# One program per engine across the two halves of a decoder kernel, in place of two blocks with a barrier

### What does this kernel compute?

```python
def reference(x, ctx, mask, ...):
    # layer 0
    x = x + L0_attn(layernorm(x))            # qkv, clip, norms of q and k, ALiBi, causal softmax, Wout
    x = x + L0_xattn(layernorm(x), ctx)      # rmsnorm of q and k, softmax over 128 context rows, o_proj
    x = x + L0_ffn(layernorm(x))             # W_base, softmax gates over 8 experts of rank 16, threshold
    # layer 1
    x = x + L1_attn(layernorm(x))            # grouped heads, causal softmax, Wo
    x = x + L1_xattn(layernorm(x), ctx)      # Wq, bq, Wk, bk, softmax, values are ctx itself
    x = x + softplus(scale) * (layernorm(x) @ sign)
```

### What was edited?

Both blocks become one: each engine goes from its last step of the first half straight to its first step of the second. The order of the steps on each engine is the same; the steps of the cross-attention's drain from slot 14 on are written at the head of the second half's lists. Semaphores are no longer cleared: the second half takes those of the first half over, and every wait counts on from the value that the first half left (a `Signal` holds the semaphore and that base; it is 0 in the first half). In place of the barrier there are single waits at the seam. As the first half's keys and values are still read while the second half begins, its buffers lie elsewhere: the key halves (k_hi, k_lo) in `big` in place of `small`, the expert rows in `small`, and so on. The steps themselves are as they were.

```diff
+class Signal:
+    def __init__(self, sem, base=0):
+        self.sem, self.base = sem, base
+    def at(self, count):
+        return self.sem, count + self.base
...
+    def again(self, name):
+        if self.spent:
+            old, total = self.spent.pop()
+            return Signal(self.alive[old].sem, total)
+        return self.sem("late_" + name)
...
+class Seam:
+    def queries_done(self, eng):
+        eng.wait_ge(*self.A.full[0].at(TURNS))
+    def outs_done(self, eng):
+        eng.wait_ge(*self.A.full[1].at(TURNS))
+    def query_bank_free(self, eng):
+        eng.wait_ge(*self.A.free[0].at(TURNS + 1))
+    def x_whole(self, eng, b):
+        eng.wait_ge(*self.A.free[1].at(TURNS - NB + b + 2))
...
-        slots(NKV // 2 - 1, LAG, n_slots + LAG, n_slots)
+        slots(NKV // 2 - 1, LAG, DRAIN, n_slots)
+        last[name] = lambda what, s: step(what, s, NKV // 2 - 1, (NKV // 2 - 1) * n_slots + s)
...
 class Experts:
...
-        k_hi, k_lo, *lay = carve(chip.small, [(CH * NB * P, F16), (CH * NB * P, F16)] + [
+        k_hi, k_lo = chip.big[:, 8192:10240].bitcast(F16), chip.big[:, 12288:14336].bitcast(F16)
+        lay = carve(chip.small[:, 4096:], [
...
         if what == "small_load":
+            sp.wait_ge(*self.seam.q_lo.at(TURNS))
...
                 if n == 0:
+                    self.seam.query_bank_free(pe)
-                    pe.wait_ge(self.lxk_lo_dve, 1)
-                    pe.wait_ge(self.lxk_lo_pool, 1)
+                    pe.wait_ge(*self.lxk_lo_dve.at(1))
+                    pe.wait_ge(*self.lxk_lo_pool.at(1))
...
         if what == "lxk_hi":
             if n == 0:
-                act.wait_ge(chip.staged[0], self.before[0])
+                self.seam.queries_done(act)
+                act.wait_ge(*chip.staged[0].at(self.before[0]))
...
         if what == "lxq_hi":
             if n == 0:
+                self.seam.outs_done(act)
...
         if what == "in_stats":
+            self.seam.x_whole(dve, n)
             self.rows_in.stats(dve, n)
...
 def decoder(nc, io):
     with ExitStack() as ctx:
         chip = Chip(nc, ctx, io)
-        run(chip, lambda sem: first_half(chip, sem))
-        for i in range(2):
-            chip.n_staged[i] += 64 * 2 * (NKV // 2)
-        run(chip, lambda sem: second_half(chip, sem))
+        with chip.begin():
+            first = first_half(chip, chip.sem)
+            run(chip, [first, second_half(chip, chip.again, first.signals)])
```

More of the change, by code:

```diff
@@ L80, in credit @@
         for s in self.free:
[L81 removed]
+            eng.sem_inc(s.sem, 1)
     def use(self, k, it=0, per=0):
@@ L327, in after @@
     if not isinstance(count, int) or count > 0:
-        eng.wait_ge(signal, count)
+        eng.wait_ge(*signal.at(count))
 def steps_of(text):
@@ L438, in scalar @@
             if n == 0:
-                act.wait_ge(chip.staged[b % 2], 16 * (b // 2 + 1))
+                act.wait_ge(*chip.staged[b % 2].at(16 * (b // 2 + 1)))
             full, hi, _ = self.pieces(b, n)
-            nc.scalar.activation(hi, full, ACT.Copy).then_inc(self.mat_hi, 1)
+            nc.scalar.activation(hi, full, ACT.Copy).then_inc(self.mat_hi.sem, 1)
         if what == "row_hi":
-            act.wait_ge(self.turned, b + 1)
-            nc.scalar.activation(chip.rows(0, b), self.bank(b)[:], ACT.Copy).then_inc(self.hi, 1)
+            act.wait_ge(*self.turned.at(b + 1))
+            nc.scalar.activation(chip.rows(0, b), self.bank(b)[:], ACT.Copy).then_inc(self.hi.sem, 1)
         if what == "ctx_hi":
             at = slice(b * D, (b + 1) * D)
-            act.wait_ge(self.ctx_in[b * 2 // NB], 16)
-            nc.scalar.activation(chip.cT[0][:, at], self.cstage[:, at], ACT.Copy).then_inc(self.ctx_hi, 1)
+            act.wait_ge(*self.ctx_in[b * 2 // NB].at(16))
+            nc.scalar.activation(chip.cT[0][:, at], self.cstage[:, at], ACT.Copy).then_inc(self.ctx_hi.sem, 1)
     def vector(self, dve, what, n, b):
@@ L494, in self_attention @@
     else:
[L495 to L498, removed]
+        phl, pT = carve(chip.small, [(4096, F16), (4096, F16)])
+        qs, ks, qT, kT, ck = carve(chip.big[:, LATE:8192], [
+            (2048, F16), (512, F16), (2048, F16), (512, F16), (2 * P, F32)])
+        prob = chip.big[:, 10240:12288]
+        cq, o, ohl, oT = carve(chip.big[:, 14336:], [(512, F32), (512, F32), (1024, F16), (1024, F16)])
+        assert L1_OUT.start == 14336 + 512
     nmax, rinv, qst, qmv, qve, qrs, v_hi, v_lo, causal, ident = carve(chip.small if first else chip.z, [
@@ L743, in step @@
                                    lambda half, c: v_aug[half][:, kv * 17:(kv + 1) * 17], 1)
-                last.then_inc(pv_done, 1)
+                last.then_inc(pv_done.sem, 1)
             if what == "p_turn":
-                pe.wait_ge(exped, b * NG + (n + 1))
+                pe.wait_ge(*exped.at(b * NG + (n + 1)))
                 bank_free(pe, n, b)
@@ L772, in step @@
                 if n == CH - 1:
-                    last.then_inc(out_done, 1)
+                    last.then_inc(out_done.sem, 1)
         return schedule(nc.tensor, "tensor", step)
@@ L910, in step @@
                 nc.vector.tensor_copy(parts(quarter(qs, n))[:, :, :, 0, :],
[L911 removed]
+                                      full.unsqueeze(2).to_broadcast([P, 16, 2, HD])).then_inc(q_hi.sem, 1)
             if what == "k_hi":
[L913 removed]
+                dve.wait_ge(*k_taken.at(b + 1))
                 if begins(b):
[L915 removed]
+                    dve.wait_ge(*prepared.at(4))
                 after(dve, k_turned[0], b * 16)
@@ L971, in rms_stats @@
                                               op0=ALU.mult, op1=ALU.add, accum_out=ss[:, i:i + 1])
-    last.then_inc(chain, 1)
-    dve.wait_ge(chain, k + 1)
+    last.then_inc(chain.sem, 1)
+    dve.wait_ge(*chain.at(k + 1))
     return nc.vector.tensor_scalar(eps_out, ss, 1.0 / P, EPS, ALU.mult, ALU.add)
@@ L1138, in step @@
-                nc.gpsimd.tensor_tensor(lo, full, hi, ALU.subtract).then_inc(self.x_done, 1)
+                pool.wait_ge(*self.x_hi.at(CH * b + m + 1))
+                nc.gpsimd.tensor_tensor(lo, full, hi, ALU.subtract).then_inc(self.x_done.sem, 1)
             if what == "key_root":
-                pool.wait_ge(self.var, b * 2 + (m + 1))
+                pool.wait_ge(*self.var.at(b * 2 + (m + 1)))
                 after(pool, self.scaled, b * 2 + (m - 1))
-                nc.gpsimd.tensor_tensor(self.rk[m], self.ve[m], self.chip.mhalf[:, 0:GH], ALU.pow).then_inc(self.root, 1)
+                nc.gpsimd.tensor_tensor(self.rk[m], self.ve[m], self.chip.mhalf[:, 0:GH], ALU.pow).then_inc(self.root.sem, 1)
@@ L1192, in step @@
                 if m == 0:
-                    act.wait_ge(self.chip.staged[b], self.staged[b])
-                    act.wait_ge(layer.signals["k_taken"], NB)
+                    act.wait_ge(*self.chip.staged[b].at(self.staged[b]))
+                    act.wait_ge(*layer.signals["k_taken"].at(NB))
                 full, hi, _ = self.pieces(self.v_slots[b], b, m)
-                nc.scalar.activation(hi, full, ACT.Copy).then_inc(self.w_hi, 1)
+                nc.scalar.activation(hi, full, ACT.Copy).then_inc(self.w_hi.sem, 1)
@@ L1197, in step @@
             if what == "query_weight_hi":
                 if m == 0:
-                    act.wait_ge(self.chip.staged[b], self.staged[b] + 16)
-                    act.wait_ge(layer.signals["v_done" if b == 0 else "out_done"], NB)
+                    act.wait_ge(*self.chip.staged[b].at(self.staged[b] + 16))
+                    act.wait_ge(*layer.signals["v_done" if b == 0 else "out_done"].at(NB))
                 full, hi, _ = self.pieces(self.x_slots[b], b, m)
-                nc.scalar.activation(hi, full, ACT.Copy).then_inc(self.x_hi, 1)
+                nc.scalar.activation(hi, full, ACT.Copy).then_inc(self.x_hi.sem, 1)
@@ L1281, with __init__, out_bank_free, score_bank_free @@
 LAG = 6
+DRAIN = 14
+TURNS = 2 * NB * (NKV // 2)
+class Seam:
+    def __init__(self, last, A, S, O, q_lo):
+        self.last, self.A, self.S, self.O, self.q_lo = last, A, S, O, q_lo
+    def queries_done(self, eng):
[4 more added lines that the diff above has]
+        eng.wait_ge(*self.A.free[0].at(TURNS + 1))
+    def out_bank_free(self, eng):
+        eng.wait_ge(*self.A.free[1].at(TURNS + 1))
+    def x_whole(self, eng, b):
+        eng.wait_ge(*self.A.free[1].at(TURNS - NB + b + 2))
+    def score_bank_free(self, eng, i):
+        eng.wait_ge(*self.S.free[i].at(TURNS // 2 + 1))
+    def value_bank_free(self, eng, i):
+        eng.wait_ge(*self.O.free[i].at(TURNS // 2 + 1))
 def cross_attention(chip, sem, layer, even, odd):
@@ L1300, in cross_attention @@
     PARTS = NB // 2
+    last = {}
     def turned(t, s):
@@ L1309, in cross_attention @@
     O = Ring("O", chip.psum[6:8], sem)
-    qf_ready, squares, var, root, qn_ready, q_hi, q_lo, q_turned = (
-        sem(f"cross_{n}") for n in ("qf_ready", "squares", "var", "root", "qn_ready", "q_hi", "q_lo", "q_turned"))
```

(220 more changed lines are left out.)

935 lines of the change are left out of this document (487 added, 448 removed), and 3 rows, old and new, of the table SPENT.

### What does the profiler show before the change?

One profiled execution on the slowest core, in us unless ns is written; L12 is line 12 of the kernel. 1 busy time (PEld: TensorE's weight loads), 2 busy tenths in 40 slices (PEclk: granted clock), 3 DMA queues, 4 the chain that ended last, 5 costly groups with the idle time before them and its releaser, 6 DMA issues. The chain is left out here.

```text
span 965.0 us, 21225 instructions
## 1 busy us (share of the span) xinstructions
PE 899.9 (93%) x6504; PEld 465.1 (48%) x6504; DVE 781.6 (81%) x2090; ACT 636.2 (66%) x1787; POOL 662.4 (69%) x689
## 2 busy tenths in 40 slices
PE   4899999799999999999999999999769999999978
PEld 2355554344444554555555555545325555555543
DVE  6897887558867899899999999999658877677685
ACT  3788889644555676667766776676524588898561
POOL 5788888777775766766676676666338787675674
PEclk9899998799999999999999999999989997999999
DMA  9899999986555766665556556556526598987665
GB/s 358 177 175 164 180 173 184 177 175 122 97 87 133 126 135 113 120 129 112 124 124 127 107 125 130 112 119 131 110 64 155 132 149 148 152 154 130 116 159 144
DMA packets 384303, 136.32 MB, mean 141 GB/s; under 512 B 369760, under 2 KB 370400, under 8 KB 381792
## 3 DMA queue, kind: packets, MB, share of 16 engines
q1 hardware_dynamic: 384224, 135.39, 70.0%
HBM read 42.01 MB, written 2.10 MB: 46 GB/s over the span
## 5 line engine op out<-in xcount | busy, mean ns | idle before, releaser
L157 PE MATMUL bank<-w_hi,hT 128*128 128x512 f16 (+2 forms) x1024 | 320.0, 374 | 6.4 <-DVE hT L467 2.7
L157 PE MATMUL bank<-w_lo,hT 128*128 128x512 bf16 (+2 forms) x512 | 189.9, 373 | 0.0
L157 PE MATMUL bank<-w_hi,small 128*128 128x512 f16 x512 | 162.8, 379 | 7.8 <-DVE small L1567 7.8
L157 PEld LDWEIGHTS bank<-w_hi,hT 128*128 128x128 f16 (+1 forms) x1024 | 101.1, 100 | 109.9 <-issue 17.0
L1393 POOL TENSOR_TENSOR small<-small,mhalf 128x4 f32<-128x4 f32 x64 | 64.8, 1013 | 128.0 <-DVE small L974 128.0
L661 POOL TENSOR_TENSOR big<-big 128x512 f16<-128x512 f32 x96 | 111.4, 1169 | 27.0 <-DVE big L940 13.8
L1494 ACT ACTIVATE small<-small 128x128 f32<-128x128 f32 x256 | 98.7, 389 | 0.7 <-DVE small L1555 0.7
L157 PE MATMUL bank<-w_lo,small 128*128 128x512 bf16 x256 | 97.0, 379 | 0.0
L157 PE MATMUL bank<-small,big 128*128 128x17 f16 (+2 forms) x960 | 77.5, 213 | 9.4 <-DMA big<-big 6.5
L1409 POOL TENSOR_TENSOR w_lo<-stage,w_hi 128x512 bf16<-128x512 f32 x64 | 84.8, 1324 | 0.4 <-ACT w_hi L1530 0.4
L823 ACT ACTIVATE big<-bank,small 128x128 f32<-128x128 f32 x256 | 72.4, 381 | 17.3 <-DVE small L929 16.7
(11 more groups left out here) (210 smaller groups left out, 2110.0 us busy)
## 6 DMA issues: line engine op xcount, KB each, us to landing
stage<-in_weights SPq DMA_DIRECT2D x16, 1024.0 KB, 6.5
stage<-in_weights SPq DMA_DIRECT2D x64, 256.0 KB, 2.8
big<-big SPq DMA_TRANSPOSE x168, 3.3
small<-in_ctxT SPq DMA_DIRECT2D x2, 1024.0 KB, 12.0
big<-in_ctx SPq DMA_DIRECT2D x2, 1024.0 KB, 5.5
out<-x SPq DMA_DIRECT2D x8, 256.0 KB, 2.5
big<-in_vectors SPq DMA_DIRECT2D x5, 256.0 KB, 11.1
x<-in_x SPq DMA_DIRECT2D x2, 512.0 KB, 7.0
```

Source lines behind the costliest of these rows:

```text
L157: last = nc.tensor.matmul(out, lhs(a, c), rhs(b, c), start=start and n == 0, stop=stop and n == 3 * chunks - 1)
```

### How long did it take before?

| | before |
|---|---|
| median time of 3 runs | 960.87 us (960.7 to 962.9) |
| profiled execution, span | 965.0 us |
| PE busy | 899.9 us (93%) |
| DVE busy | 781.6 us (81%) |
| POOL busy | 662.4 us (69%) |
| ACT busy | 636.2 us (66%) |
| PE busy in the slice of 24 us around 710 us | 6 tenths |
| PE busy in the slices from 434 to 700 us | 9 tenths or more in each |

### Did it help?

The kernel needs nearly the same time, 0.4% more.

| | before | after |
|---|---|---|
| median time of 20 runs | 962.63 us (959.47 to 966.04) | 967.35 us (963.49 to 969.58) |
| ratio after / before | | 1.004, 95% interval 1.0028 to 1.0053 |
| profiled execution, span | 965.0 us | 965.3 us |
| its own time | | 967.03 us |
| PE busy | 899.9 us | 899.2 us |

What follows compares the result with a forecast made beforehand. Nothing is full at the seam, where a chain of engines behind the meeting bounds the time; the second half is nearly full on TensorE. 960.9 less 3.9 gives 957.0 us, between 954.0 and 960.0.

Steps and rivals of the forecast that it cites:

- The gain at the seam: Where the first half meets the second: removing the meeting of all engines saves 3.9 us, most of it kept afterwards.
- first key product: TensorE's first work of the second half: starts at about 712.4 us instead of 716.16, 3.8 us earlier.
- the layer norm: Behind the seam: first scaling 3.2 us earlier, 3 to 4.5 us for the whole chain to the first transposes.
- the 3.9 us of the sum: Whole kernel: the total saving, taken from 960.9 us to give 957.0 us.
- a worse alignment of the transposes and VectorE with GpSimd: Second half, behind the seam: some of the gain may be lost this way; no size given.
- the seam's own waits are met earlier: At the seam: the waits there cost nothing, as their conditions are already met; no size given.
- the slow start: TensorE behind the seam: shorter idle time may also spare it, but the layer norm ends last there; no size given.
- The rival named: Cross-attention loop: base-plus-count waits cost instructions, lengthening it 2%, some 5 us, to about 962 us; 0.08 for slower.
- TensorE's full stretch: Cross-attention loop: said to be full from 434 to 700 us, the stretch that the rival would lengthen.
- the starting time: Whole kernel before the change: 960.9 us, from which the forecast subtracts its gain.

### Why was the prediction wrong?

The forecast was 957.0 us, 3.9 us less than before, with a chance of 0.08 for slower; the kernel took 967.35 us against 962.63 us. The gain at the seam is there, 3.2 us in the two traces. What outweighs it is one wait that the change adds 170 us behind the seam, ahead of a product on TensorE: TensorE stands idle for 4.70 us, and with the slower matmuls behind it the loss is 5.35 us. This cause is read from the two traces and the code; no run takes the wait away, so it is not shown by an experiment.

**The gain at the seam was right in mechanism and near in size.** The prediction had TensorE start its first key product 3.8 us earlier, since ScalarE and GpSimd would prepare the weights under the drain and VectorE would end last. The traces show 3.85 us: from 6.78 to 2.93 us behind the start of the last VectorE step of the first half (TensorE's own idle time fell from 6.81 to 2.97 us), and the wait that ends it is now for VectorE's low half, as forecast. For the layer norm it had 3 to 4.5 us; at 732 us, behind the first transposes, 3.2 us are left, 0.7 us less than the 3.9 us of the sum.

**The second half keeps that gain until 875 us.** Matmul by matmul the changed kernel's lead moves only from 5.48 us at 732 us to 5.23 us at 875 us. So the loss that the prediction did name for this part, a worse alignment of the transposes and VectorE with GpSimd, is 0.25 us.

**The step that failed: waits other than the seam's were put at nothing.** The prediction kept most of the gain, since the second half has the same order of steps and "the seam's own waits are met earlier". At the seam that held: the first key product is released by the weights' low half and by no wait of the seam. But no wait of the change was looked for anywhere else. The cut diff ahead of the prediction leaves out that the change also adds two waits to TensorE's g products, which form a matrix for the last cross-attention, 170 us behind the seam:

```diff
+                if what == "g" and n == 0:
+                    pe.wait_ge(*self.k_taken.at(NB))
+                if what == "g" and n == 1:
+                    pe.wait_ge(*self.p_taken.at(3 * (NB - 1)))
```

Ahead of the first, at 871.74 us, TensorE has no idle time. By the other the second g product waits until `p_taken`, counted from its base, stands at 3 x 7 = 21. On the chip TensorE then stood idle for 4.70 us, and that wait ended when VectorE's low half of the probabilities (a 128x512 subtraction of 0.68 us from PSUM) ended at 880.78 us. This is the only idle time of TensorE that the trace lists between 875 and 890 us in the changed kernel. The product's other wait for VectorE is old and asks for the low halves of the eight key products (a count of 8). It doesn't ask for the low half of the first g product (the ninth), which ended at 880.18 us.

The count is one too high for what it protects. The second g product writes the PSUM bank `psum[5]`. `p_taken` counts the reads of the banks through which TensorE turns the probabilities of groups 1, 4 and 7 of each sequence; groups 1 and 7 use `psum[4]`, group 4 uses `psum[5]`. The 21st read is that of group 7 of the seventh sequence, on `psum[4]`; the last read of `psum[5]` is the 20th. TensorE's own list has the value product of group 4 before the second g product, and that product already waits for the 20th. So a count of 20 is met by the order of TensorE's own list, which fits the kernel before running this place with no wait and no idle time.

**Why one count costs 4.7 us.** TensorE's list puts the transpose of group 7 only three steps ahead of the second g product, at 875.25 us, and VectorE's list puts nearly all of its pending work ahead of the read: two maxima, the reciprocal and product for the attention output, one cast, three steps of statistics and the low half of the first g product, nine in all. It begins the first of them at 876.25 us, once the scores are there, and the read at 880.10 us. In the kernel before, TensorE had gone on: its second g product ran from 881.38 us while VectorE was still at the maxima that start at 881.48 us, and the read came at 885.33 us, 4 us behind the product that now waits for it. The lists were kept as they are; a wait that ties two of their places together made an order that was good into one with a hole.

**The clock adds to it.** Behind the idle time the granted clock is 0.66 over five microseconds, so part of it at the lower level of 1.2 GHz, and the twelve matmuls of the product take 4.37 us (880.92 to 885.29) where they took 2.77 (881.38 to 884.15). That is 1.60 us more. The offset (the start of a matmul in the trace of after less that of the same one in the trace of before) goes from -5.23 to -0.46 us over the idle time and to +1.14 us over the product, 6.4 us in all, of which a microsecond comes back by 889 us; the kernel before had short waits of TensorE for transfers there, 0.5 us in all, which the changed one has not. So the offset changes by 5.35 us. The Trainium skill, "TensorE: Matmul & The Clock Gate", section "What's actually happening", states that the engine runs at 1.2 GHz after it has been idle and at 2.4 GHz when busy; the 0.66 and the longer matmuls of this trace agree. The idle time of 2.97 us at the seam is followed by matmuls of 0.63 us as in the kernel before, so the slow start that by the prediction the shorter idle time might also spare was not spared.

**The rival named was not the right one.** The prediction's way to a slower time was that a base added to every count would stretch the loop of the cross-attention by some 5 us. That loop lies in the first half, where the base is 0. The offset there is -2.44 us at 312.6 us and -2.44 us at 678.8 us: the loop costs nothing more. The bases that aren't 0 stand in the second half, whose lead stays within 5.0 to 5.6 us up to 875 us. The new time was in an ordinary wait on a constant. (TensorE's full stretch also ends sooner than was said: in the slice from 675 to 700 us of the kernel before it is busy for 7 tenths only.)

**The sum, and what stays open.** From the two traces: -3.2 us at the seam and +5.35 us at the second g product are +2.1 us. The times say about +3.9 us (ratio 1.004, interval 1.0028 to 1.0053, which is 2.7 to 5.1 us). Some 2 us are not located. The profiled execution of before was already 2.4 us behind at 199.6 us, in a part of the work whose steps and order are the same, 1.79 us of it before 44 us. There the offset moves in steps of 0.21 us a matmul, where the same matmuls start 0.43 us apart in one trace and 0.22 us apart in the other, and it moves both ways. That points, as does before's profiled execution, which by an estimate took 966.8 us (its span of 965.0 us and the 1.8 us by which times lie above spans in the changed kernel's runs) where its slowest timed run took 966.04 us, to the scatter of one execution; a gain that the changed kernel has in every run can't be ruled out from one trace of each. Of the 10.35 us between the forecast and the median after, 1.8 us are the starting time (960.87 us was the median of 3 runs, 962.63 us that of 20), 0.7 us the smaller gain and 5.35 us the added wait; 2.5 us are open.

Nor has a run without the added count been made, so that the 5.35 us would come back is an inference from the traces and not shown. 967.35 - 5.35 = 962.0 us, an estimate, would only draw level with the kernel before, while the gain at the seam alone would give 962.63 - 3.2 = 959.4 us; the 2.6 us between the two are what is open by the medians. That TensorE stood still until the step that the added wait asks for was done, and that its instruction has no other wait for a step so late, the trace and the code show; that nothing else would hold it at that place they don't.

### What carries over to other kernels?

When a barrier is taken out, list every new single wait, not only those at the old barrier: each ties a place in one engine's list to a place in another's, and can cost what the second list puts ahead of its place, here nine steps of VectorE and 4.7 us. For each, write down the buffer or bank that it protects and the last step that touches this very one; a count over several banks is easily one too high. Also ask whether an earlier step of the same engine already waits for as much.

When the spans of two profiles agree, lay the same instructions of both beside each other before saying that nothing happened: here 3.2 us gained and 5.35 us lost hid in spans 0.3 us apart. Compare also the profiled execution with the timed runs: before's was the slowest by the estimate.

### What did the runs show of the hardware?

Behind a pause of 4.70 us on TensorE twelve matmuls, at a granted clock of 0.66 in these five microseconds, took 4.37 in place of 2.77 us, 1.60 us more. After the pause of only 2.97 us at the seam the next matmuls took 0.63 us in the timeline as well (0.38 at the full rate), as they had after 6.81 us, so in these two traces shortening the pause to 3 us didn't save the slow matmuls. The meeting of all engines with the clearing of semaphores was small by itself: from the end of VectorE's last step at 710.07 us to its first step behind the meeting at 711.74 us are 1.7 us; the rest of the 3.8 us by which the first key product came earlier was work that could not start under the drain.
